# Expert tiles in a loop, four under way, with fetches issued ahead of writes, and attention sums turned in two steps

### What does this kernel compute?

```python
h = _layernorm(x) * (1 + ca) + sa
# attention: q, k, v = h @ qkv_w.T + qkv_b, 16 heads of width 8
k_keep = int(tgt_len * 0.4)                      # 819 keys a head, chosen by a routing score
_, top_idx = jax.lax.top_k(rs_t, k_keep)
sparse = jnp.where(keep[:, :, None, :], attn, NEG_INF)
w = softmax(sparse); out = einsum('bhqk,bhkd->bhqd', w, v)
x = x + ga * out
h = _layernorm(x) * (1 + cb) + sb
# experts: one of 8 a row, by argmax of h @ router_w.T
h1 = jnp.square(jax.nn.relu(einsum('btd,edh->ebth', h, expert_fc)))   # 128 -> 512
out_e = einsum('ebth,edh->ebtd', h1, expert_proj)                      # 512 -> 128
x = x + gb * (the row's own expert's out_e)
```

### Which lines change?

Three things change together. (1) The ring of gathers has four places, not eight and sixteen: four fetches run ahead, each lands in one of four row buffers (HS n % 4), the turned rows go to four buffers too, and fetch n+4 is issued before write n. (2) TensorE, ScalarE and VectorE take the tiles' steps in a hardware loop: tiles 0 to 3 are written out, tiles 4 to 19 are a loop of four rounds of four tiles, and the last three are written out; in the loop the waits are against values of a register, and addresses come from it. GpSimd's part stays written out. (3) The sums of attention are turned in two steps: four matmuls with `sum_groups` (32 columns) as the loaded side and 128 columns of OS streamed, each into its own group of 32 partitions, a copy by ScalarE to SUMS, and one transpose of 128 by 128. The first step stands in step k=2 of the chunk, the transpose (and the turn of the maxima) in k=4; before, all was in k=3.

```diff
-FETCH = 8
+FETCH = 4
+FULL = SLOT_TILES // FETCH
...
+        SUMS = sb("SUMS", [P, P])
...
             def fetch(n):
-                if n >= NT:
-                    pool.wait_ge(y_ready, n - NT + 1)
                 pool.indirect_dma_start(
-                    HS[:, n % NT, :], None, rows_dram,
+                    HS[:, n % FETCH, :], None, rows_dram,
...
             for n in range(SLOT_TILES):
                 pool.wait_ge(y_ready, n + 1)
+                if n + FETCH < SLOT_TILES:
+                    fetch(n + FETCH)
                 pool.indirect_dma_start(
                     out[0], ..., YS[:, n, :], None, ...)
-                if n + FETCH < SLOT_TILES:
-                    fetch(n + FETCH)
...
             def copy_o(n):
                 act.wait_ge(pv_done, 4 * (n + 1))
                 if n >= 1:
+                    act.wait_ge(sum_done, n)
+                nc.scalar.activation(OS[:, :], OP[:, :], ACT.Copy).then_inc(o_copied, 1)
+
+            def copy_sum(n):
+                act.wait_ge(sum_done, n + 1)
+                if n >= 1:
                     act.wait_ge(otr_done, n)
-                nc.scalar.activation(OS[:, :], OP[:, :], ACT.Copy).then_inc(o_copied, 1)
+                nc.scalar.activation(SUMS[:, :], summed(n), ACT.Copy).then_inc(sum_copied, 1)
...
                 weights(n, 2, 3)
+                if n >= 1:
+                    copy_sum(n - 1)
                 if n % NQ == 1 and n // NQ + 1 < NP:
                     copy_kt(n // NQ + 1)
                 weights(n, 3, 2)
...
-            def turn_o(n, tiles):
+            def sum_groups(n):
                 pe.wait_ge(o_copied, n + 1)
-                for t in tiles:
-                    last = mm(turned_o(n)[:, 32 * t:32 * t + 32], OS[:, P * t:P * t + P], cc("sum_groups"),
+                if n + 1 < NCH:
+                    pe.wait_ge(exp_done, KSTEPS * (n + 1) + 2)
+                for t in range(4):
+                    last = mm(summed(n)[32 * t:32 * t + 32, :], cc("sum_groups"), OS[:, P * t:P * t + P],
                               start=True, stop=True)
-                if tiles[-1] == 3:
-                    last.then_inc(otr_done, 1)
+                last.then_inc(sum_done, 1)
+
+            def turn_o(n):
+                pe.wait_ge(sum_copied, n + 1)
+                nc.tensor.transpose(turned_o(n), SUMS[:, :], ident).then_inc(otr_done, 1)
...
                     if k == 3:
                         scores(n, k, 0, True)
                         unit()
-                        if n >= 1:
-                            turn_o(n - 1, (0, 1))
                         unit()
-                        if n >= 1:
-                            turn_o(n - 1, (2, 3))
                         if n in LIST_BESIDE:
+                            pe.wait_ge(sum_copied, n)
                             index_mm(LIST_BESIDE[n])
...
-                        if n + 1 < NCH:
-                            turn_m(n + 1)
                         continue
                     scores(n, k, e, True)
                     unit()
+                    if k == 4:
+                        if n >= 1:
+                            turn_o(n - 1)
+                        if n + 1 < NCH:
+                            turn_m(n + 1)
...
+                    if k == 2 and n >= 1:
+                        sum_groups(n - 1)
...
-            def turn_rows(n):
-                pe.wait_ge(fetched[n % FETCH], 16 * (n // FETCH + 1))
-                if n >= 2:
-                    pe.wait_ge(hst_ready, n - 1)
-                nc.tensor.transpose(ST[:, n % 2, 512:512 + P], HS[:, n % NT, 0:E], ident).then_inc(hst_done, 1)
+            def turn_rows(m, j):
+                pe.wait_ge(fetched[j % FETCH], 16 * m + 16 * (j // FETCH + 1))
+                if not isinstance(m, int) or FETCH * m + j >= 2:
+                    pe.wait_ge(hst_ready, FETCH * m + (j - 1))
+                nc.tensor.transpose(ST[:, j % 2, 512:512 + P], HS[:, j % FETCH, 0:E], ident).then_inc(hst_done, 1)
...
-            for n in range(SLOT_TILES):
-                if n + 1 < SLOT_TILES:
-                    up(n + 1)
-                if n + 2 < SLOT_TILES:
-                    turn_rows(n + 2)
-                down(n)
+            def step(m, j):
+                if not isinstance(m, int) or FETCH * m + j + 1 < SLOT_TILES:
+                    up(m, j + 1)
+                if not isinstance(m, int) or FETCH * m + j + 2 < SLOT_TILES:
+                    turn_rows(m, j + 2)
+                down(m, j)
+
+            turn_rows(0, 0)
+            turn_rows(0, 1)
+            up(0, 0)
+            for j in range(FETCH):
+                step(0, j)
+            with pe.Fori(1, FULL, 1) as m:
+                for j in range(FETCH):
+                    step(m, j)
+            for j in range(SLOT_TILES - FETCH * FULL):
+                step(FULL, j)
```

More of the change, by code:

```diff
@@ L312, in tokens_of @@
                 n = NQ * (i - 3) + 3
-                return (ST[0:2 * CODES, (KSTEPS * n + 3) % 2, 768:768 + 2 * ROWS],
+                return (ST[0:2 * CODES, (KSTEPS * n + 3) % 2, 832:832 + 2 * ROWS],
                         ST[:, (KSTEPS * (n + 1) + 3) % 2, 896:896 + STEPS])
@@ L324, in turned_o, with summed @@
                 return SC[:, 0, 0:P]
-            return ST[:, (KSTEPS * (n + 1) + 3) % 2, 640:640 + P]
+            return ST[:, (KSTEPS * (n + 1) + 3) % 2, 704:704 + P]
+        def summed(n):
+            if n == NCH - 1:
+                return SC[:, 1, 0:P]
+            return ST[:, (KSTEPS * (n + 1) + 3) % 2, 576:576 + P]
         def cc(name):
@@ L398, in build @@
         kt_ready = sem("kt_ready")
+        sum_done = sem("sum_done")
+        sum_copied = sem("sum_copied")
         otr_done = sem("otr_done")
@@ L817, in _ @@
             copy_o(NCH - 1)
+            copy_sum(NCH - 1)
             copy_ot(NCH - 1)
@@ L834, in _, with turned_rows, squared_relu @@
             nc.scalar.activation(LE[:, 1, :], LE[:, 0, :], ACT.Exp).then_inc(exp2_done, 1)
-            def turned_rows(n):
-                act.wait_ge(hst_done, n + 1)
-                nc.scalar.activation(HT[:, P * n:P * n + P], ST[:, n % 2, 512:512 + P],
+            def turned_rows(m, j):
+                act.wait_ge(hst_done, FETCH * m + (j + 1))
+                nc.scalar.activation(HT[:, P * (j % FETCH):P * (j % FETCH) + P], ST[:, j % 2, 512:512 + P],
                                      ACT.Identity, bias=mod_col[:, 3:4], scale=one_cb[:, 0:1])\
                     .then_inc(hst_ready, 1)
-            def squared_relu(n):
-                b = n % 2
-                act.wait_ge(up_done, n + 1)
-                if n >= 2:
-                    act.wait_ge(down_done, n - 1)
+            def squared_relu(m, j):
+                b = j % 2
+                act.wait_ge(up_done, FETCH * m + (j + 1))
+                if not isinstance(m, int) or FETCH * m + j >= 2:
+                    act.wait_ge(down_done, FETCH * m + (j - 1))
                 nc.scalar.activation(RL[:, b, :], SC[:, b, :], ACT.Relu).then_inc(relu_done, 1)
-                act.wait_ge(relu_done, n + 1)
+                act.wait_ge(relu_done, FETCH * m + (j + 1))
                 nc.scalar.activation(R2[:, b, :], RL[:, b, :], ACT.Square).then_inc(sq_done, 1)
-            turned_rows(0)
-            turned_rows(1)
-            for n in range(SLOT_TILES):
-                squared_relu(n)
-                if n + 2 < SLOT_TILES:
-                    turned_rows(n + 2)
+            def step(m, j):
+                squared_relu(m, j)
+                if not isinstance(m, int) or FETCH * m + j + 2 < SLOT_TILES:
+                    turned_rows(m, j + 2)
+            turned_rows(0, 0)
+            turned_rows(0, 1)
+            for j in range(FETCH):
+                step(0, j)
+            with act.Fori(1, FULL, 1) as m:
+                for j in range(FETCH):
+                    step(m, j)
+            for j in range(SLOT_TILES - FETCH * FULL):
+                step(FULL, j)
         @block.vector
@@ L1277, in _, with load_expert @@
             expert_reg = [dve.alloc_register("expert_even"), dve.alloc_register("expert_odd")]
[L1279 to L1285, removed]
+            def load_expert(m, j):
+                dve.reg_load(expert_reg[j % 2], TEI[0:1, bass.ds(FETCH * m + j, 1)])
@@ L1286, in take_fc, with take_proj @@
+            def take_fc(m, j, e):
+                if not isinstance(m, int) or FETCH * m + j >= 2:
+                    dve.wait_ge(up_done, FETCH * m + (j - 1))
+                v.tensor_copy(WFC[:, j % 2, :], WE[:, bass.ds(e, 1), 0:HD].rearrange("p a c -> p (a c)"))\
                     .then_inc(fc_ready, 1)
[L1288 to L1291, removed]
+            def take_proj(m, j, e):
+                if not isinstance(m, int) or FETCH * m + j >= 2:
+                    dve.wait_ge(down_done, FETCH * m + (j - 1))
+                v.tensor_copy(WPROJ[:, j % 2, :], WE[:, bass.ds(e, 1), HD:].rearrange("p a c -> p (a c)"))\
@@ L1292, in take_proj, with result @@
```

(54 more changed lines are left out.)

### Where does the old version spend its time?

One profiled execution on the slowest core, in us unless ns is written; L12 is line 12 of the kernel. 1 busy time (PEld: TensorE's weight loads), 2 busy tenths in 40 slices (PEclk: granted clock), 3 DMA queues, 4 the chain that ended last, 5 costly groups with the idle time before them and its releaser, 6 DMA issues.

```text
span 524.3 us, 9397 instructions
## 1 busy us (share of the span) xinstructions
PE 439.7 (84%) x3252; PEld 213.7 (41%) x3253; DVE 396.6 (76%) x1063; ACT 311.0 (59%) x457; POOL 217.5 (41%) x301
## 2 busy tenths in 40 slices
PE   3666657589999999999999999999999967089874
PEld 3332532133343333333433343333433327079864
DVE  8788948658889889688877968789889944836551
ACT  2426100357777867577667758678778873058652
POOL 3200377453405367348438525535000300077774
PEclk9898555579999989798989979899999995579997
DMA  8033500630100100010010000001000004021210
GB/s 245 1 120 95 128 8 6 226 103 5 34 2 6 35 4 5 4 34 4 6 34 3 5 23 16 5 14 24 3 2 2 16 8 141 0 78 52 66 35 16
DMA packets 20207, 21.11 MB, mean 40 GB/s; under 512 B 5740, under 2 KB 15792, under 8 KB 20160
## 3 DMA queue, kind: packets, MB, share of 16 engines
q1 hardware_dynamic: 14704, 16.12, 10.3%
q0 software_dynamic: 5168, 4.00, 3.9%
q10 hardware_dynamic: 288, 0.39, 0.2%
HBM read 14.41 MB, written 7.27 MB: 41 GB/s over the span
## 4 chain that ended last, share of the span: by engine, by line
PE 65%; DVE 15%; issue 7%; POOL 6%; DMA 5%; ACT 1%; POOLq 0%; SPq 0%; DVEq 0%; ACTq 0%
PE OP L1501 18%; PE ST L1485 12%; PE ST L1461 7%; PE SC L1439 6%; DVE tile_max L1067 5%; PE SC L1437 4%; POOL G L562 4%; PE ST L1631 3%; PE SC L1620 3%; DMA KV<-rows_dram,owner 2%; PE OP L1509 2%; DVE PR L937 2%; DMA G<-kv_dram,idx 1%; PE OP L1586 1%; PE ST L1391 1%
## 5 line engine op out<-in xcount | busy, mean ns | idle before, releaser
L1067 DVE TENSOR_REDUCE tile_max<-SC 128x1 f32<-128x410 f32 (+1 forms) x512 | 271.2, 577 | 59.0 <-PE SC L1437 55.9
L791 ACT ACTIVATE PR<-ST 128x1024 f32<-128x1024 f32 (+1 forms) x224 | 208.4, 961 | 59.4 <-PE ST L1485 58.8
L562 POOL DMA_INDIRECT G<-kv_dram,idx x104 | 106.6, 1025 | 149.5 <-ACT PR L791 91.2
L1501 PE MATMUL OP<-PR,VS 128*32 128x512 f32 x768 | 108.8, 640 | 5.0 <-POOL VS L611 4.7
L1485 PE MATMUL ST<-QS,KT 51*128 51x512 bf16 (+1 forms) x416 | 109.0, 400 | 1.8 <-DMA QS<-MT 1.5
L1437 PE MATMUL SC<-KT,QS 48*128 48x410 bf16 x256 | 80.2, 368 | 2.3 <-ACT KT L757 1.0
L1439 PE MATMUL SC<-KT,QS 48*128 48x409 bf16 x128 | 47.0, 367 | 3.7 <-DVE tile_max L1067 0.3
L1485 PEld LDWEIGHTS ST<-QS,KT 51*128 51x128 bf16 (+1 forms) x416 | 29.1, 96 | 50.1 <-issue 38.0
L686 POOL DMA_INDIRECT KV<-rows_dram,owner x23 | 24.3, 1056 | 50.5 <-DVE owner L1273 43.8
L1441 PE MATMUL SC<-KT,QS 48*128 48x358 bf16 x128 | 43.3, 338 | 0.7 <-DVE tile_max L1067 0.7
L1461 PE MATMUL ST<-C,OS 128*128 128x32 f32 x248 | 38.8, 281 | 0.2
(11 more groups left out here) (257 smaller groups left out, 561.6 us busy)
## 6 DMA issues: line engine op xcount, KB each, us to landing
kv_dram<-KV SPq DMA_DIRECT2D x4, 512.0 KB, 2.9
WE<-in_w_fc SPq DMA_DIRECT2D x1, 2048.0 KB, 8.8
WE<-in_w_proj SPq DMA_DIRECT2D x1, 2048.0 KB, 14.4
G<-kv_dram,idx POOLq DMA_INDIRECT x104, 2.5
q_parts_dram<-QP SPq DMA_DIRECT2D x3, 512.0 KB, 3.7
QS<-q_parts_dram SPq DMA_DIRECT2D x16, 96.0 KB
X<-in_x SPq DMA_DIRECT2D x4, 256.0 KB, 6.5
QS<-q_parts_dram SPq DMA_DIRECT2D x16, 64.0 KB
```

What stands on the lines that cost most here:

```text
L562: pool.indirect_dma_start(G[:, i % 2, slot_of(s), :], None, kv_dram, bass.IndirectOffsetOnAxis(ap=idx[:, i, s:s + 1].bitcast(U32), axis=0) ...
L791: nc.scalar.activation(PR[:, k, 0:cols], ST[:, (KSTEPS * n + k) % 2, 0:cols], ACT.Exp, scale=float(D) ** -0.5).then_inc(exp_done, 1)
L1067: v.tensor_reduce(tile_max[:, n % 2, at_col:at_col + 1], bank(RING_AT["unit", u])[:, 0:410 - f], AX.X, ALU.max).then_inc(s_reduced, 1)
L1501: last = mm(OP[32 * g:32 * g + 32, :], VS[:, i % 2, tile, :], PR[:, k, 512 * e:512 * e + 512], start=first, stop=False, skip_group_check=True)
```

### What were the times without the change?

| what | value |
|---|---|
| time, median of three runs | 524.75 us |
| the profiled execution's own time, and its span | 526.13 us, 524.3 us |
| busy over the span: TensorE, VectorE, ScalarE, GpSimd | 439.7, 396.6, 311.0, 217.5 us |
| chain of waits, shares: TensorE, VectorE, GpSimd, DMA | 65%, 15%, 6%, 5% |
| 120 to 430 us (310 us, attention): TensorE, VectorE, ScalarE, GpSimd busy | 301.02, 256.84, 229.15, 123.42 us, granted clock 0.95 |
| 462 to 486 us (24 us, experts): TensorE, VectorE, ScalarE, GpSimd busy | 24.00, 13.62, 18.23, 18.52 us, clock 0.93 |
| 486 to 518 us (32 us, experts): the same | 25.41, 15.14, 17.77, 23.79 us, clock 0.95 |
| chain in the experts' stage: first gather issued, last result added | 456.7 us, 517.1 us |

### What was expected?

TensorE was taken to bound attention and GpSimd's indirect DMAs the experts' stage. Attention's 13 us gain against the experts' 13 us loss, plus 1 us for register waits and loop branches, gave 525.5 us, range 512 to 537.

### What happened to the run time?

The edit cost 1.6% of the run time.

| | before | after |
|---|---|---|
| median time of ten runs each | 524.16 us | 534.65 us |
| ratio, after to before | | 1.0162, 95% interval 1.0105 to 1.0218 |
| profiled execution's own time, and its span | 526.13 us, 524.3 us | 534.94 us, 533.1 us |
| first gather of the experts' rows starts | 457.45 us | 449.90 us |
| last write of the experts ends on GpSimd | 520.26 us | 529.06 us |

The kernel became slower by 1.6%. (The medians hold a few slower runs, which the ratio leaves out.) The two parts can be read off apart in the profiled executions: the first gather starts 7.55 us earlier, and the experts' stage takes 16.4 us more. The sum, 8.8 us, is the difference of the two spans.

What follows compares the result with a forecast made beforehand.

Steps and rivals of the forecast that it cites:

- 13 us gained in attention: Attention, TensorE the limit: a shorter turn of the sums saves 13 to 20 us over 31 chunks, 13 expected to arrive.
- 14 us lost in the experts' stage: Experts' stage: 13 us more from gathers issued only when an earlier tile is added, 1 us for register waits and branches.
- The loop of the gather: Experts' stage: down, VectorE's copy, gate and add, gather, turn, down; now carries two tiles, taken as 6 us.
- the ring: Experts' stage: the same loop from turn to turn, seen once before at 5.43 us, 2.79 of it the DMA.
- a collision with GpSimd's own 5.4 us: Experts' stage: GpSimd needs 5.4 us for the same two tiles in its own order, so 6 us is taken.
- The nine rounds: Experts' stage: from the first result at 467 us, nine 6 us rounds and four last tiles end near 530 us.
- 2.45 us a tile of before: Experts' stage: the old pace per tile, set against 6 us for two tiles after the change.
- the new turn by pieces seen in the kernel before: Attention: four matmuls at 0.36 us and a transpose of at most 0.33 replace two 0.56 us pieces, 0.43 less a chunk.
- VectorE's maxima already end part of the waits: Attention: a reason, with one more ScalarE copy a chunk, to expect 13 us of the 13 to 20.
- a slower kernel by a TensorE whose clock is lowered as it waits among the experts: Experts' stage: TensorE waits so much that its clock is lowered, 537 us; slower by over 2% had chance 0.18.
- a faster kernel, by a gather's ring and GpSimd that fit at 5.4 us for two tiles: Experts lose only 7 us while attention gives the whole 20: 512 us; faster by over 2% had chance 0.22.

### Why was the prediction right in its time and where its terms were off?

The forecast was 525.5 us in a range of 512 to 537, made of 13 us gained in attention and 14 us lost in the experts' stage. The time was 534.65 us, slower by 1.6%: inside the range, but in its upper part. That the experts' stage would lose by waiting for gathers was right. The gain in attention was 7.55 us instead of 13, the loss 16.4 us instead of 14, and both errors went to the slow side. Several steps behind these two terms did not hold.

**The main cause.** The kernel became slower because the gather's latency is now on the path. With four gathers under way, tile n+4 can be fetched only when tile n is added, and TensorE wants those rows just ahead of the down multiply of tile n+2. The experts' stage, from the first gather to the last write, went from 62.8 to 79.2 us. With the tile loop written out and nothing else altered it was 78.5 us; with eight gathers under way besides, 62.0 us. So 16.5 us is the depth with all that follows from it, and at most 0.7 us the hardware loop.

**The loop of the gather: forecast 6 us for two tiles, measured 6.16 in a quiet round and 6.5 on average.** The forecast took the ring as the trace of before seemed to have it, 5.43 us, and added 0.57 us for a collision with GpSimd's own 5.4 us. That 6 came so near is in part luck, as two errors cancelled. The first is the launch. In the kernel before GpSimd was running one DMA straight after another (timeline of GpSimd, the kernel before):

```profile
494.19 1.16 POOL L686 DMA_INDIRECT KV<-rows_dram,owner  x1 [0.30 <-DVE PR L1299]
495.65 1.02 POOL L695 DMA_INDIRECT out<-PR,owner  x1 [0.31 <-issue]
496.98 1.03 POOL L686 DMA_INDIRECT KV<-rows_dram,owner  x1 [0.30 <-DVE PR L1299]
```

The gather at 496.98 us starts 0.30 us after the write ahead of it, as every gather there does, and by the code it waits only for a tile added sixteen tiles earlier. So it was not released by the result that the chain of waits put 0.26 us in front of it, and the 5.43 us were GpSimd's own pace (5.44 us for two tiles on average) and no ring. Where GpSimd really stands waiting, as in the changed kernel, the gather starts 0.76 us after VectorE's end (507.47 to 508.23 us, with the pieces of 0.49 and 0.19 us in it). The pieces read before, with this launch, make 5.93 us; the kernel with the loop written out has 5.90. The second error is the collision, which is not seen: between two gathers of the ring GpSimd fits its write, gather and write, and then waits.

The nine rounds, forecast at 54 us, took 58.4 us. Three of them, of 8.09, 7.63 and 6.96 us, hold the excess: the first waits for a gather of 4.00 us, the second has a gap on GpSimd (below), and the first and the third have TensorE at its lower clock. The forecast's 2.45 us a tile of before matches no measured pace (2.72 us a tile between gathers); its sum does not use it.

The Trainium skill, DMA: Bandwidth & Descriptors, section "Anatomy of one DMA — SWDGE (gpsimd) path", gives a GpSimd-issued DMA about 2.0 us that do not depend on size, plus the bytes over 436 GB/s, and puts most of the 2 us into the receipt of the last write. For 131 KB (128 rows of 256 four-byte numbers) that is an estimate of 2.3 us by this page. The trace has a median of 2.8 us from issue to landing for these gathers (2.1 to 4.0 us), half a microsecond more, and the measurement decides. It is also 2.7 us with eight under way, where the stage is short again: the latency is not shortened there but hidden.

**The order on GpSimd.** With four under way, the loop written out and the write ahead of the gather, the write stands in the ring: the stage took 91.9 us instead of 78.5, and the ring 7.07 us instead of 5.90. With eight under way the order made no difference (62.1 and 62.0 us).

**Attention: forecast 13 us, measured 7.55 us up to the first gather.** This is the mis-sized term. The forecast priced the new turn by pieces seen in the kernel before: four matmuls with 32 loaded columns at 0.36 us, and a transpose of at most 0.33 us, in place of 1.12 us. The sum of the two held. One chunk at the full clock, the changed kernel's chain of waits for the first step and the transpose:

```profile
377.81 0.04 issue
377.85 0.42 PE ST L1499 x8
...
379.57 0.26 PE ST L1505
```

0.42 and 0.26 us, so 0.44 us a chunk came free. But a plain chunk became only 0.18 us shorter, 9.48 to 9.30 us. The forecast said that VectorE's maxima already end part of the waits, and took 13 us from a gain of 13 to 20. Busy time of 370 to 410 us, the granted clock at full in both (columns: length of the stretch, then busy us of TensorE, its weight loads, VectorE, ScalarE, GpSimd, then the granted clock); the kernel before, then after:

```profile
370.00:410.00 40.00, 39.55 (x322) 15.00 (x314) 35.97 (x83) 31.01 (x42) 2.35 (x5) 1.00 0.01 2
```

```profile
370.00:410.00 40.00, 38.83 (x321) 12.24 (x325) 36.37 (x87) 32.02 (x49) 5.21 (x6) 1.00 0.01 2
```

VectorE is busy 36 of 40 us in both, so four us of idle time are all that a faster TensorE can take from it. With maxima over half the columns the same two-step turn made a chunk 0.41 us shorter (8.98 to 8.57 us) and the kernel 15 us faster instead of 7. So 0.23 us, about half of the freed 0.44 us a chunk, was taken by VectorE's maxima. Two smaller losses stand in the starts of ScalarE's copies: the chunks that begin a pair of heads went from 10.27 to 10.36 us, and the last two from 7.39 and 6.54 to 7.86 and 7.03 us, where by the order of the code nothing runs beside the new copy and the second step (argued, not tried).

The larger part of what attention did give came with the clock. From the first of these copies to the last are 313.43 us before and 304.78 us after, 8.65 us less, of which a start later by 1.02 us takes some back. Of the 31 chunks, 24 had the full granted clock in both kernels, and they are 2.6 us shorter together. The other seven had a mean granted clock of 0.66 to 0.87 in one kernel or both (all seven before, three after), and they give 6.0 us. So the forecast's mechanism, a shorter turn in every chunk, brought 2.6 us where the clock was the same, of the 13 forecast. That the gain came to 7.55 us and not to less is luck: a clock that falls less often was no term of the forecast. Two of the chunks, the eighth and the sixteenth, took 10.80 and 11.08 us before, at a clock of 0.84 and 0.85; they take 9.3 us at the full clock in the changed kernel and in the kernel with the attention part alone. That the new turn is what keeps the clock up is not shown, as a single trace of the kernel before stands behind it.

The Trainium skill, TensorEngine Tiling (Array Packing), section "When to Use Tiling", says that a side of 32 columns allows four tiles of columns at once, if need be by swapping what is loaded and what is streamed. The change does just that, and this case's trace agrees: eight passes of 128 streamed columns take 0.36 to 0.42 us of the chain with 32 columns loaded, and 0.89 us with 128 loaded in the experts' up multiply.

**The rivals of the forecast.** One was a slower kernel by a TensorE whose clock is lowered as it waits among the experts. It came in part. Over 486 to 530 us TensorE was busy 29.79 of 44 us and the mean granted clock was 0.96, but from 469.2 to 472.6 us and from 496.5 to 499.9 us it was 0.50, after TensorE had stood idle for 2.29 and 3.07 us. Up, turn and down of a tile took 3.4 us in the chain of waits there, and 1.9 us at the full clock, so an estimate of the cost is 1.5 us each. The kernel before has one such stretch too (513.2 to 516.6 us), so of the 16.4 us this explains some 1.5 us. The other rival was a faster kernel, by a gather's ring and GpSimd that fit at 5.4 us for two tiles. It did not come: with the launch of 0.76 us in place of 0.26 us the ring alone takes 5.9 us.

**What is open.** Beside the ring, the changed kernel has one gap of 2.5 us on GpSimd that waits for nothing the profile names; VectorE had ended its add at 489.50 us:

```profile
488.95 1.01 POOL L705 DMA_INDIRECT out<-PR,owner  x1 [0.31 <-issue]
492.50 1.13 POOL L694 DMA_INDIRECT KV<-rows_dram,owner  x1 [2.53 <-issue]
```

With the loop written out it is there too, once, 2.64 us; with the write first there are two, 2.51 and 3.46 us; with eight under way there is none. What it is was not tried. It holds TensorE up: the idle time of 3.07 us ahead of the second low-clock stretch follows it. Why the gather at 464.18 us took 4.00 us is open as well; the kernel before has one of 4.00 us too.

### What carries over to other kernels?

When fewer gathers are kept under way, write down the ring that a buffer goes round, from "result done" through launch, landing, and each engine in between to the next "result done", and divide by the tiles that it carries; compare that with the busiest engine's time for as many tiles. Take the launch from a place where the issuing engine stood waiting, not from one where it was behind. Then look at the granted clock in short stretches, as a mean over the stage hides where it fell. When work is taken off the busiest engine, the gain is bounded by what the second busiest has idle in the same stretch, and a run with the second one's work halved tells at once whether that was the bound.

### What did the runs show of the hardware that was not expected?

- The hardware loop on three engines, with every wait against a register and addresses from it, cost at most 0.7 us over four rounds (79.2 against 78.5 us), though some 70 waits stand in a round (8 a tile on TensorE, 4 on ScalarE, 5 on VectorE).
- An indirect DMA set off by a GpSimd that was waiting begins 0.76 us after the end of VectorE's add, and lands 2.8 us later; set off in a row they come every 1.33 us.
- TensorE at 68% busy had a mean granted clock of 0.96 from 486 to 530 us, with a stretch of 3.4 us at 0.50 in it. With the write ahead of the gather the mean from 486 to 518 us was 0.79. With eight gathers under way the clock was at full from 460 us to the end of the experts' matmuls.
